# Selection rows of the leaf stage: another layout in DRAM, reads in two halves, and a leaf output that starts behind the first half

**Profile.** One profiled execution on the slowest core, in us unless ns is written; L12 is line 12 of the kernel. 1 busy time (PEld: TensorE's weight loads), 2 busy tenths in 40 slices (PEclk: granted clock), 3 DMA queues, 4 the chain that ended last, 5 costly groups with the idle time before them and its releaser, 6 DMA issues.

```text
span 793.5 us, 17352 instructions
## 1 busy us (share of the span) xinstructions
PE 722.3 (91%) x6590; PEld 454.5 (57%) x6591; DVE 534.1 (67%) x1075; ACT 424.6 (54%) x1464; POOL 307.3 (39%) x232
## 2 busy tenths in 40 slices
PE   8889999999986878899897899998897999999997
PEld 5678788887864323334355466665553464654646
DVE  5775956966855999997657877776636555533335
ACT  2544647456463868784301789997461443334221
POOL 1357522313123789897570568886000000000000
PEclk9999999999999999999998599999998999999999
DMA  7302521330000000000000000000015332333201
GB/s 199 92 19 57 133 80 28 106 107 14 3 28 1 2 0 0 2 0 1 27 1 11 1 2 3 3 3 2 1 38 127 90 74 58 61 76 81 54 0 55
DMA packets 24461, 32.50 MB, mean 41 GB/s; under 512 B 3514, under 2 KB 18650, under 8 KB 24218
## 3 DMA queue, kind: packets, MB, share of 16 engines
q1 hardware_dynamic: 24378, 31.39, 16.1%
HBM read 29.94 MB, written 1.44 MB: 40 GB/s over the span
## 4 chain that ended last, share of the span: by engine, by line
PE 34%; DVE 10%; POOL 7%; ACT 5%; issue 4%; DMA 2%; DVEq 0%; SPq 0%; POOLq 0%; ACTq 0%
PE bank L1146 9%; PE bank L1165 7%; POOL pool L491 5%; PE bank L1175 4%; DVE pool L1628 3%; POOL pool L483 3%; PE bank L1049 2%; ACT pool L1993 2%; ACT bank L2031 2%; DMA pool<-leaf_rows 1%; PE bank L1031 1%; PE bank L869 1%; PE bank L1059 1%; DVE st L1211 1%; DVE pool L1635 1%
## 5 line engine op out<-in xcount | busy, mean ns | idle before, releaser
L473 POOL TENSOR_TENSOR pool<-pool,rs 128x1024 f32<-128x1024 f32 x32 | 60.7, 1897 | 139.8 <-DVE rs L1443 139.8
L2155 ACT ACTIVATE pool<-bank,b 128x512 f32<-128x512 f32 x96 | 66.0, 688 | 79.6 <-PE bank L1146 79.2
L1993 ACT ACTIVATE pool<-bank,nmx 128x128 f32<-128x128 f32 x256 | 90.1, 414 | 9.8 <-DVE nmx L1538 8.8
L1936 ACT ACTIVATE pool<-bank,nmx 128x128 f32<-128x128 f32 x256 | 90.0, 422 | 0.1
L523 POOL TENSOR_TENSOR pool<-pool 128x512 f32<-128x512 f32 x64 | 82.0, 1311 | 15.8 <-ACT pool L2041 15.7
L572 POOL MEMSET pool<- 128x2048 f32 x1 | 1.8, 1805 | 219.2 <-PE bank L1165 219.2
L1146 PE MATMUL bank<-xnT,w 128*128 128x512 f32 x192 | 85.4, 593 | 0.0
L1628 DVE TENSOR_TENSOR_SCAN pool<-bank,pool 128x512 f32<-128x512 f32 x64 | 76.2, 1208 | 0.4 <-issue 0.3
L491 POOL TENSOR_TENSOR pool<-pool,rs 128x1024 f32<-128x1024 f32 x32 | 60.7, 1898 | 34.7 <-DVE rs L1564 34.4
L1936 ACT ACTIVATION_READ_ACCUMULATOR pool<-bank,nmx 128x1 f32 x256 | 67.2, 262 | 0.0
L996 PE MATMUL bank<-pool,ident 128*128 128x512 f32 x128 | 66.0, 602 | 0.0
(11 more groups left out here) (221 smaller groups left out, 1435.1 us busy)
## 6 DMA issues: line engine op xcount, KB each, us to landing
pool<-in_ctxT SPq DMA_DIRECT2D x32, 192.0 KB, 4.3
pool<-leaf_rows SPq DMA_DIRECT2D x12, 512.0 KB, 10.4
bselb<-leaf_rows SPq DMA_DIRECT2D x12, 512.0 KB, 10.0
cx<-in_ctx SPq DMA_DIRECT2D x8, 192.0 KB, 2.6
ctxT<-in_ctxT SPq DMA_DIRECT2D x1, 1536.0 KB, 10.2
x_sb<-in_x SPq DMA_DIRECT2D x4, 256.0 KB, 9.9
w<-in_q_w SPq DMA_DIRECT2D x2, 512.0 KB, 3.9
w<-in_k_w SPq DMA_DIRECT2D x2, 512.0 KB, 4.2
```

The lines of the kernel that those rows point to most:

```text
L473: g.tensor_tensor(own, own, rs[:, t % 2, 8 * half:8 * half + 8, None].broadcast_to([P, 8, KEYS]), ALU.mult).then_inc(S_("xa_norm"), 1)
L1936: ex = act.activation(prob[t % 2][:, h, :], ps(g)[:, P * j:P * j + P], ACT.Exp, bias=nmx[:, h:h + 1], accum_out=sm[:, t % 2, h:h + 1])
L1993: ex = act.activation(prob1[t % 2][:, h, :], ps(g)[:, P * m:P * m + P], ACT.Exp, bias=nmx1[:, h:h + 1], accum_out=sm1[:, t % 2, h:h + 1])
L2155: act.activation(hT[g2 % 2][:, k, :], ps(n % 4), ACT.Relu, bias=b1[:, w, k:k + 1]).then_inc(S_("lf_h"), 1)
```

**Starting point.**

- median of 3 runs: 798.36 us (795.3 to 803.38)
- profiled execution: 795.32 us, span 793.5 us
- granted TensorE clock, mean of the span: 0.97
- PE / DVE / ACT / POOL busy: 91% / 67% / 54% / 39%
- pool<-leaf_rows, 12 issues of 512 KB: 10.4 us from issue to landing (median)
- bselb<-leaf_rows, 12 issues of 512 KB: 10.0 us

**Reference program.**

```python
def _fff(x, node_w, node_b, w1, b1, w2, b2):        # once each for q, k, v; DEPTH = 4, N_LEAVES = 16
    xf = x.reshape(-1, D)
    cur = jnp.zeros((N,), jnp.int32)
    for _ in range(DEPTH):
        score = jnp.einsum('nd,nd->n', xf, node_w[cur]) + node_b[cur]
        cur = 2 * cur + 1 + (score >= 0).astype(jnp.int32)
    sel = jax.nn.one_hot(cur - N_NODES, N_LEAVES, dtype=xf.dtype)
    hidden_all = jax.nn.relu(jnp.einsum('nd,ldh->lnh', xf, w1) + b1[:, None, :])
    hidden = hidden_all * sel.T[:, :, None]
    return jnp.einsum('lnh,lho->no', hidden, w2) + sel @ b2
q, k, v = _fff(x, q_...), _fff(x, k_...), _fff(x, v_...)
attn = jax.nn.softmax(jnp.einsum('bqd,bkd->bqk', q, k) * scale, axis=-1)
x = x + jnp.einsum('bqk,bkd->bqd', attn, v)
```

**Patch.** The selection is stored in DRAM by chunk, by which of the two leaves of a block, and by tree and block, so that the rows of four blocks lie behind each other: a partition reads a half as one piece of 4 KB, where it read pieces of 1 KB. A store is now two transfers, a read of one group four (two halves, each with both leaves), and each half has a semaphore of its own. VectorE waits for each half just ahead of its multiplication. TensorE's leaf output of q and k starts when the first half is multiplied, and waits for the second half behind its fourth block and behind the steps of other chunks that stand there. The leaf output of v waits for both halves, as before.

```diff
--- before.py
+++ after.py
@@ -218,7 +218,7 @@
         ctx4_in = [sem(f"ctx4_in{n}") for n in range(3)]
         s_out = sem("out_written")
         leaf_out = [sem(f"leaf_out{n}") for n in range(2)]
-        selx_in = [sem(f"selx_in{n}") for n in range(2)]
+        selx_in = [[sem(f"selx_in{n}{h}") for h in range(2)] for n in range(2)]
         names = {}
 
         def S_(name):
@@ -382,16 +382,18 @@
             def rows_out(c):
 
                 sp.wait_ge(S_("tr_sel"), c + 1)
-                sp.dma_start(leaf_rows[:, CW * c:CW * c + CW], sel[:, CW * c:CW * c + CW]).then_inc(leaf_out[c % 2], 16)
+                for u in range(2):
+                    sp.dma_start(leaf_rows[c, u], sel[u:96:2, CW * c:CW * c + CW]).then_inc(leaf_out[c % 2], 16)
 
             def spread(g2):
 
                 c, w = divmod(g2, 3)
-                for u in range(2):
-
-                    rows_u = leaf_rows[32 * w + u:32 * w + u + LV - 1:2, CW * c:CW * c + CW]
-                    sp.dma_start(selx[g2 % 2][64 * u:64 * u + 64],
-                                 rows_u[None].broadcast_to([64, NB, CW])).then_inc(selx_in[g2 % 2], 16)
+                for half in range(2):
+                    kk = slice(NB // 2 * half, NB // 2 * (half + 1))
+                    for u in range(2):
+                        rows_u = leaf_rows[c, u, 16 * w + kk.start:16 * w + kk.stop]
+                        sp.dma_start(selx[g2 % 2][64 * u:64 * u + 64, kk],
+                                     rows_u[None].broadcast_to([64, NB // 2, CW])).then_inc(selx_in[g2 % 2][half], 16)
 
             rows_out(0)
             sp.wait_ge(S_("x1_km"), 2 * T)
@@ -401,7 +403,7 @@
                     if c:
                         rows_out(c)
 
-                    sp.wait_ge(leaf_out[c % 2], 16 * (c // 2 + 1))
+                    sp.wait_ge(leaf_out[c % 2], 32 * (c // 2 + 1))
                 if g2 >= 2:
                     sp.wait_ge(S_("lf_m"), 2 * (g2 - 1))
                 spread(g2)
@@ -1150,7 +1152,7 @@
 
                 c, w = divmod(g2, 3)
                 r = slice(32 * w, 32 * w + 32)
-                pe.wait_ge(S_("lf_m"), 2 * (g2 + 1))
+                pe.wait_ge(S_("lf_m"), 2 * g2 + (1 if w < 2 else 2))
                 if g2 % 3 == 0:
                     pe.wait_ge(S_("tr_sel"), c + 1)
                 if g2 >= 2:
@@ -1162,6 +1164,7 @@
                     for k in range(NB):
                         if k == NB // 2:
                             later_chunks(s)
+                            pe.wait_ge(S_("lf_m"), 2 * g2 + 2)
                         mm = pe.matmul(o, w2[:, w, k, :], hT[g2 % 2][:, k, :], start=False, stop=(k == NB - 1))
                 else:
                     for t in range(CT):
@@ -1798,11 +1801,11 @@
                 later_chunks(4 * g2)
                 if g2 < 3 * CH:
 
-                    dve.wait_ge(selx_in[g2 % 2], 32 * (g2 // 2 + 1))
                     for half in range(2):
                         if half == 1:
                             later_chunks(4 * g2 + 1)
                         kk = slice(NB // 2 * half, NB // 2 * (half + 1))
+                        dve.wait_ge(selx_in[g2 % 2][half], 32 * (g2 // 2 + 1))
                         dve.wait_ge(S_("lf_h"), NB * g2 + kk.stop)
                         dve.tensor_tensor(hT[g2 % 2][:, kk, :], hT[g2 % 2][:, kk, :], selx[g2 % 2][:, kk, :],
                                           ALU.mult).then_inc(S_("lf_m"), 1)
@@ -2232,7 +2235,7 @@
         aps[name] = nc.dram_tensor("in_" + name, m.shape, mybir.dt.from_np(m.dtype), kind="ExternalInput").ap()
     out = nc.dram_tensor("out_0", (128, T, D), F32, kind="ExternalOutput").ap()
 
-    leaf_rows = nc.dram_tensor("leaf_rows", (96, T * 128), BF16, kind="Internal").ap()
+    leaf_rows = nc.dram_tensor("leaf_rows", (4, 2, 48, 512), BF16, kind="Internal").ap()
     build(nc, aps, out, leaf_rows)
     r = run(nc, [arrays], core_ids=[0])
     return r.results[0]["out_0"].transpose(1, 0, 2).reshape(B, 64, D)
```

**Outcome.** Change in run time: -1.2%.

| | before | after |
|---|---|---|
| median of 4 runs | 797.83 us (795.3 to 803.38) | 788.98 us (787.26 to 790.74) |
| profiled execution | 795.32 us, span 793.5 us | 790.74 us, span 789.0 us |
| ratio | | 0.9883, 95% interval 0.9844 to 0.9923 |

The kernel became 8.85 us faster, 1.2%; by the interval the gain is between 6.1 and 12.4 us. The profiled execution is the fastest of the four of the kernel before and the slowest of the four of the changed one, so the two spans differ by less, 4.5 us.

A forecast was written before the change was run, and what follows sets the result against it. TensorE bounds the kernel, held by the first group's read. Removing that gate gives 5.06 + 2.93 + 0.5 = 8.5 us; a new wait takes part back, leaving 5.5: 798.4 - 5.5 = 792.9 us, range 788 to 798.5.

The forecast's parts named there:

- All other groups' reads land ahead of their use: Reads of every group but the first: already landed when needed, so faster or slower transfers there should be worth nothing.
- The reads land early, one half after the other: First group's read: first half at 592 to 594 us, second by about 596; both multiplications end near 598.3.
- The 8.5 us: Leaf output of the first group: gain from removing the gate by itself, 5.06 + 2.93 + 0.5 us.
- new wait: Transpose of next chunk's rows (L773), behind the fourth block: TensorE idles about 2.7 us, its input ready at 604.8.
- 5.06 us of idle time: TensorE ahead of the first group's leaf output, 598.12 to 603.18 us: this idle goes as the leaf output starts at once.
- 2.93 us of L1165: First eight leaf matmuls: 6.37 us at the fallen clock instead of 3.44, to be won back.
- 0.5 us of L1161: The L1161 pair at the fallen clock: about 0.5 us extra, to be won back.
- the sum: Whole kernel: L773 moves from 610.41 to about 604.9, 5.5 us gained and kept behind it; 798.4 - 5.5 = 792.9 us.
- The shorter idle does not drop the clock: TensorE ahead of the next chunk's transpose: an idle of about 2.7 us is expected to leave the granted clock up.
- starting the leaf output at once: TensorE, done with its hidden blocks at 598.12 us, could start the leaf output without waiting; multiplications end near 598.3.

**Why the prediction was right, and where its steps missed.**

Times below are counted from the start of the first selection, in the profiled execution of each kernel; the "stage" runs from there to the node matmuls of the next chunk. "The transposes" are those of the next chunk's normalised rows, which TensorE's program has behind the fourth block of the first group's leaf output (L1165 before, L1168 changed). VectorE makes their input behind both multiplications of the first group and the first one of the second group.

The forecast was 792.9 us, 5.5 less than before; measured are 788.98, near the lower end of the stated range of 788 to 798.5, and 1.2% faster where the most likely outcome (0.66) was a change within 1%.

| | 2nd multiplication ends | transposes start | TensorE idle ahead of them | next 8 leaf matmuls | stage |
|---|---|---|---|---|---|
| before | 18.32 | 25.61 | 0 (5.06 earlier) | 3.44 (6.37 for the first 8) | 29.65 |
| changed | 13.22 | 18.87 | 1.39 | 3.44 | 23.40 |
| changed, both halves awaited first | 16.10 | 21.78 | 3.59 | 5.13 | 28.01 |
| changed, old layout (1 KB pieces) | 14.68 | 20.33 | 2.86 | 4.76 | 26.34 |
| changed, no early leaf output | 13.28 | 18.93 | 1.36 | 3.44 | 23.47 |
| before, early leaf output alone | 18.09 | 23.75 | 3.57 | 5.10 | 29.98 |
| before, TensorE filled for its first wait | 18.36 | 24.55 | 1.91 | 4.80 | 30.60 |
| both halves awaited, TensorE filled ahead of the transposes | 14.93 | 20.60 | 0.55 | 3.44 | 25.14 |

**The main cause.** The gain of the stage comes from the first group's read, which, in halves and in larger pieces, lands sooner. VectorE had both halves multiplied 18.32 us behind the selection before and 13.22 us after, and its first normalised tile was ready 5.20 us sooner (24.02 to 18.82). TensorE, which before came to that tile 1.6 us late, now waits for it. So the transposes start 6.74 us earlier (25.61 to 18.87); 0.49 us goes back because they are now paced by VectorE's tiles (1.09 us to the next leaf matmul, 0.60 before), which leaves 6.25 us. Behind that point the two traces take 182.50 us each, so the reads used there gave nothing.

**"All other groups' reads land ahead of their use": not so for the second group's.** The prediction put nothing on that read. In the kernel before it landed about 20.7 us behind the selection, when VectorE took it up (20.67), and with TensorE's first wait filled on the kernel before it landed at 21.13, VectorE waited 0.46 us for it and it stood on the chain of waits. The changed VectorE asks for it at 15.47 us. It had landed by 14.9, so the change sped up this read too, and the gain rests on both. An estimate from these rows: from the start of that multiplication to the first tile are 3.35 us, so with the second read still at 20.7 the first tile would be ready at about 24.05, as before, and hardly more than 1 us of the gain would be left. No run changes this read alone. That the step did no harm to the forecast is luck.

**The reads land early, one half after the other: right.** The prediction put the end of the second multiplication 13.5 us behind the selection; it was 13.22. With both halves awaited ahead of the first multiplication it was 16.10 and the stage 4.6 us longer than in the changed kernel (1.69 of it by the clock, and 0.68 as the read landed later in that execution); with the old layout it was 14.68 and the stage 2.9 us longer (1.32 by the clock). The two losses add up to 7.5 us, more than the 6.25, as the clock fell in both runs.

**The larger pieces, and the four transfers.** The 1 MB in pieces of 4 KB is ready for its second multiplication 7.56 us behind the first issue, in pieces of 1 KB and four transfers 9.79 us, in pieces of 1 KB and two transfers, as before, 11.21 us. So about 2.2 us come with the pieces and 1.4 with the halves. The 9.79 is from one execution; with pieces of 4 KB four traces have 7.06 to 8.25 us, with the kernel before and its two variants three have 11.00 to 11.25. The whole span moves its data in 15693 packets instead of 24461. The Trainium skill, page "DMA: Bandwidth & Descriptors", section "Why small descriptors are slow (HBM only)", tells of a fixed overhead for each packet inside the transfer engine; the trace agrees in direction, but no run tells that overhead from other causes.

**The 8.5 us are not all to be had, because of a new wait: right.** The prediction took 5.06 us of idle time, 2.93 us of L1165 and 0.5 us of L1161 at half clock, and then said that TensorE would soon stand ahead of the transposes, waiting for VectorE. It does, in every kernel tried here but the one before. In that one VectorE's first tile was ready at 24.0 us (608.82 - 584.80) and the transposes started at 25.61: idle time and low clock together cost only 1.6 us on top of VectorE's chain. With the leaf output started early on the kernel before, the transposes started at 23.75 us, 1.86 sooner, and the stage was no shorter (29.98 us), as the clock fell behind the new wait.

**The size of the new wait: too large.** Forecast 2.7 us, measured 1.39. The step took the end of all four normalised tiles (1.12 us of work) as what TensorE needs, but the first transpose starts with the first tile, 0.36 us into that work: 0.76 us of the difference. The rest is the second multiplication, which ended 0.28 us earlier than forecast, TensorE, which came to the transposes 0.2 later, and 0.1 us of VectorE's steps. The forecast left out the 0.49 us by which the tiles pace the transposes. The stage gained 6.25 us where the sum had 5.5.

**"The shorter idle does not drop the clock": came true, in part by luck.** At 1.39 us the clock stayed at 1.00, 2.4 GHz. With the old layout, at 2.86 us, close to the forecast 2.7, it fell to 1.2 GHz and the next eight matmuls took 4.76 us instead of 3.44; at 3.57 and 3.59 us (the early leaf output on the kernel before, both halves awaited) they took 5.10 and 5.13. With the 3.59 us filled with three matmuls, which left 0.55, it stayed at 1.00. So the error in the size of the wait probably spared the forecast 1 to 2 us that the clock would have taken. The length alone does not settle it: behind 2.64 us, ahead of the leaf output, the clock stayed at 1.00, and a wait of 1.46 us ahead of the stage, the same in every trace, dropped it in one of eight (the rows stand in the last section). Each kernel has one trace, so none shows how often the clock would fall behind the 1.39 us. The Trainium skill, page "TensorE: Matmul & The Clock Gate", section "HAM oscillation — how this bites in real kernels", describes how a wait for data lets the clock gate throttle TensorE so that the next tile starts slow; the runs with 2.86 us and more agree with that.

**The early leaf output: no part of the gain.** The prediction counted on TensorE starting the leaf output at once, and it does, but the edit of TensorE's wait has no part in that: the second multiplication ends at 13.22 us, just as TensorE finishes its hidden blocks and starts the leaf output at 13.24. Taken away from the changed kernel it costs 0.07 us of the stage; put alone on the kernel before it gives a ratio of times of 0.9997 (0.9974 to 1.0019).

**What stays open.** The medians differ by 8.85 us, the stage by 6.25; the interval (6.1 to 12.4 us) holds both. The changed kernel without the early leaf output, with the same stage, has a ratio of 0.991 (0.9882 to 0.9938). The remaining 2.6 us are not tied to the change by any run. Ahead of the stage the instructions are the same, and there the changed kernel was even 1.76 us later in its profiled execution (selection at 586.56 us, 584.80 before), at a lower granted clock in some stretches (0.95 against 0.98 between 300 and 400 us). Over the eight traces the selection starts between 584.24 and 590.18 us. So that part varies from one execution to the next by more than what is missing; where its variation comes from stays open, but for one case below.

**What to carry to other kernels.**

In a pipeline whose reads are otherwise ahead of their use, look for the read that has no work to hide behind, the first, and cut its time to first use: a semaphore for each half and longer pieces were worth 6.25 us here. Look at the slack of the next read too: here the second of twelve landed just at its use, and would have held the gain back had the change not sped it up as well; the other ten gave nothing. Ahead of summing "idle time plus slow clock", follow the released engine to its next wait on another engine: the second engine's chain, not the first one's idle time, set the size of the gain. Letting the consumer start early is worth nothing when the producer's next result is what it will wait for.

**What was not expected of the hardware.**

The granted clock fell after shorter waits than the 5.06 us of the kernel before. TensorE idle for 2.86, 3.57 and 3.59 us resumed at 1.00 and fell to 0.50 within two microseconds; idle for 1.39, 1.36 and 0.55 us it kept 1.00. It also fell behind 1.91 us of idle time in the run in which a wait of 0.81 us had ended 4.2 us ahead of that, and it kept 1.00 behind 2.64 us ahead of the leaf output, so the length of the last wait alone does not decide.

Nor does the program. Ahead of the stage all eight traces have the same instructions, with a wait of 1.46 or 1.47 us ahead of the transposes of the first chunk. In seven the clock stayed at 1.00 behind it; in the run with both halves awaited it fell (0.50 from 582 to 584 us), and four L782, which stand ahead of the edited code, took 3.27 us of the chain instead of 1.73. First that run, then the changed kernel:

```profile
579.60 1.10 PE L775 MATMUL bank<-ident,xn 128*128 128x128 f32 x4 [1.46 <-DVE xn L1290]
580.54 3.44 PE L782 MATMUL bank<-xnT,pool 128*128 128x512 f32 x4
```

```profile
580.01 1.10 PE L775 MATMUL bank<-ident,xn 128*128 128x128 f32 x4 [1.46 <-DVE xn L1290]
580.95 1.89 PE L782 MATMUL bank<-xnT,pool 128*128 128x512 f32 x4
```

And the landing of the first group's read differs in the same code up to that point: with both halves awaited, the multiplications began 11.61 us behind the selection in one execution and 10.43 in the other.
